# Turning the attention output on VectorE in 32x32 blocks instead of on TensorE

**Trace summary.** One profiled execution on the slowest core, in us unless ns is written; L12 is line 12 of the kernel. 1 busy time (PEld: TensorE's weight loads), 2 busy tenths in 40 slices (PEclk: granted clock), 3 DMA queues, 4 the chain that ended last, 5 costly groups with the idle time before them and its releaser, 6 DMA issues. The chain is left out here.

```text
span 2685.1 us, 43997 instructions
## 1 busy us (share of the span) xinstructions
PE 2625.7 (98%) x13890; PEld 1941.1 (72%) x13890; DVE 1793.5 (67%) x3213; ACT 1250.1 (47%) x2097; POOL 1348.5 (50%) x634
## 2 busy tenths in 40 slices
PE   7999999999999999999998899999999999999999
PEld 5666666666666666666663688888888888888887
DVE  6666666666666666666664776676666777766765
ACT  3565555655565555555654333323333333333233
POOL 1666666666666666666662234434443433344343
PEclk9999999999999999999998899999999999999999
DMA  6667666666666665766674301111111111111110
GB/s 144 100 87 107 101 101 86 106 100 101 86 100 100 99 100 84 108 101 101 86 139 160 117 25 52 35 47 51 51 51 51 51 47 46 33 47 35 50 32 32
DMA packets 114915, 211.44 MB, mean 79 GB/s; under 512 B 12408, under 2 KB 14508, under 8 KB 114876
## 3 DMA queue, kind: packets, MB, share of 16 engines
q1 hardware_dynamic: 78012, 143.81, 23.1%
q10 hardware_dynamic: 36864, 67.13, 18.9%
HBM read 74.87 MB, written 34.18 MB: 41 GB/s over the span
## 5 line engine op out<-in xcount | busy, mean ns | idle before, releaser
L805 ACT ACTIVATE probs<-exp_bank 128x512 f32<-128x512 f32 x1024 | 589.3, 597 | 503.4 <-PE exp_bank L549 431.7
L948 DVE TENSOR_REDUCE negmax<-max_bank 128x1 f32<-128x512 f32 x1024 | 680.9, 688 | 207.6 <-PE max_bank L534 206.0
L296 POOL TENSOR_TENSOR probs_sum<-probs_sum,probs 128x2048 f32<-128x2048 f32 x124 | 572.0, 4613 | 28.0 <-ACT probs L805 21.1
L296 POOL TENSOR_TENSOR probs_sum<-probs 128x2048 f32<-128x2048 f32 x63 | 289.3, 4592 | 497.1 <-ACT probs L805 497.1
L549 PE MATMUL exp_bank<-q_stack,k_stack 100*128 100x512 f32 x1024 | 423.4, 423 | 11.1 <-ACT probs L805 11.1
L534 PE MATMUL max_bank<-k_stack,q_stack 98*128 98x512 f32 x1024 | 417.2, 408 | 4.9 <-DVE negmax L948 2.5
L549 PEld LDWEIGHTS exp_bank<-q_stack,k_stack 100*128 100x128 f32 x1024 | 193.2, 189 | 136.3 <-ACT probs L805 52.5
L534 PEld LDWEIGHTS max_bank<-k_stack,q_stack 98*128 98x128 f32 x1024 | 192.7, 188 | 107.3 <-issue 54.4
L1613 POOL TENSOR_TENSOR sT_lo<-silu,sT_hi 128x512 fp32r<-128x512 f32 x124 | 167.6, 1372 | 172.7 <-DVE sT_hi L1731 172.7
L560 PE MATMUL y_bank<-probs,v_sb 128*32 128x512 f32 x2048 | 248.9, 604 | 0.0
L1358 PE MATMUL b_work<-ident,area 128*128 128x128 f32 x1536 | 190.9, 279 | 17.0 <-DVE area L1699 9.9
(11 more groups left out here) (209 smaller groups left out, 5328.2 us busy)
## 6 DMA issues: line engine op xcount, KB each, us to landing
q_stack<-q_stage ACTq DMA_DIRECT2D x128, 256.0 KB
k_stack<-k_stage ACTq DMA_DIRECT2D x128, 256.0 KB
x_sb<-in_x SPq DMA_DIRECT2D x16, 1024.0 KB, 5.4
q_stack<-q_stage SPq DMA_DIRECT2D x64, 256.0 KB
k_stack<-k_stage SPq DMA_DIRECT2D x64, 256.0 KB
yT_scratch<-y_stage SPq DMA_DIRECT2D x64, 256.0 KB
area<-yT_scratch SPq DMA_DIRECT2D x16, 1024.0 KB, 5.1
area<-in_x SPq DMA_DIRECT2D x64, 256.0 KB, 2.7
```

Source lines behind the costliest of these rows:

```text
L296: eng.tensor_tensor(probs_sum[:, :, :], so_far, probs[:, mt, :, :], ALU.add).then_inc(probs_added, 1)
L805: act.activation(probs[:, mt, j, :], exp_bank[k % 2][:, :], ACT.Exp).then_inc(exp_done, 1)
L948: dve.tensor_reduce(negmax[:, m:m + 1], max_bank[m % 2][:, :], AXX, ALU.max, negate=True).then_inc(max_done, 1)
```

**Starting point.**

- median of 3 runs: 2685.95 us (2684.89 to 2689.11)
- the profiled execution: 2686.92 us, span 2685.1 us
- TensorE busy: 2625.7 us, 98%
- VectorE busy: 1793.5 us, 67%
- ScalarE busy: 1250.1 us, 47%
- GpSimd busy: 1348.5 us, 50%
- TensorE transpositions of the second stage (line 1358): 1536 matmuls, 190.9 us
- DMA: 114,915 packets, 211.44 MB; 12,408 under 512 B, 14,508 under 2 KB

**Task.**

```python
# layer 0: softmax attention over positions, 16 heads of 32
att = softmax(einsum('bnhl,bmhl->bnmh', q, k) + mask, axis=2)
y = einsum('bnmh,bmhl->bnhl', att, v).reshape(B, T, D)
h = layer_norm(y) * w + b                       # then (1 + scale) and shift from the condition
x1 = x + silu(h * (1.0 + scale) + shift) @ out_w + out_b
# layer 1: linear attention, 8 heads of 64
xn = ln(x1)
q, k, v = xn @ Wq + bq, xn @ Wk + bk, xn @ Wv + bv
q, k = softmax(q, axis=-1), softmax(k, axis=1)
y = q @ (k.T @ v)                               # per head
out = x1 + silu(ln(y) * (1.0 + scale) + shift) @ W_out + b_out
```

**Change tried.** The scratch tensor of y gets another layout. The first stage's copy out of PSUM permutes blocks of 32 positions, and its stores write runs of 128 numbers where they wrote 512. The second stage loads a row with four DMAs of 32 partitions each, such that transposing every 32x32 block in place yields positions on the partitions. VectorE does that with four transposes of 128x512 from SBUF to SBUF, then divides by the sums in place; A leaves TensorE and the ring. The order of the ring gets four empty places ("-"), so tiles take other banks. The sums have a semaphore of their own and are turned by TensorE between V tiles 1 and 2. On VectorE, in the middle rows, the additions for M tiles 0 and 1 come ahead of normalising y0; on GpSimd two instead of three additions of bias_result come ahead of silu's low halves.

```diff
             def store_y(b, g):
-                sp.dma_start(yT_dram[b].rearrange("(j g l) t -> g j l t", j=HG, g=NG)[g], y_stage[:, g % 2, :]).then_inc(y_stored[g % 2], DMA)
+                sp.dma_start(yT_dram[b].rearrange("q j l g r -> g (j l) q r")[g],
+                             y_stage[:, g % 2, :].rearrange("p (q r) -> p q r", q=BLOCKS)).then_inc(y_stored[g % 2], DMA)
...
-                act.activation(y_stage[:, g % 2, :], y_bank[:, :], ACT.Copy).then_inc(y_read, 1)
+                act.activation(y_stage[:, g % 2, :].rearrange("p (q t a) -> p q t a", q=BLOCKS, t=TT),
+                               y_bank[:, :].rearrange("p (t q a) -> p q t a", t=TT, q=BLOCKS), ACT.Copy).then_inc(y_read, 1)
...
+        y_blocks = area0[:, 0, :]
+
+        def y_block(tt):
+            return y_blocks.rearrange("p (c t a) -> p c t a", c=D // BLOCK, t=TT)[:, :, tt, :]
...
-        ORDER = (tiles_of("KL") + [("V", 0), ("V", 1)] + tiles_of("A") + [("V", 2), ("V", 3)] + tiles_of("MSH")
+        START = tiles_of("SCX")
+        ORDER = (tiles_of("K") + [("-", 0), ("-", 1)] + tiles_of("LVM") + [("-", 2), ("-", 3)] + tiles_of("SH")
                  + [("Q", 0), ("Q", 1)] + tiles_of("C") + [("Q", 2), ("Q", 3)] + tiles_of("JXY"))
...
             def load_y(b):
-                sp.dma_start(yT_sb, yT_dram[b].rearrange("(g p) t -> p g t", p=P)).then_inc(y_in, DMA)
-                sp.dma_start(sums_sb[:, :], sums_dram[b]).then_inc(y_in, DMA)
+                for q in range(BLOCKS):
+                    at = slice(q * BLOCK, (q + 1) * BLOCK)
+                    sp.dma_start(y_blocks[at, :].rearrange("l (j r) -> l j r", j=HG), yT_dram[b][q].rearrange("j l g r -> l j (g r)")
+                                 ).then_inc(y_in, DMA)
+                sp.dma_start(sums_sb[:, :], sums_dram[b]).then_inc(sums_in, DMA)
...
-                V(kind, b, (0, 1))
+                V(kind, b, (0,))
+                if kind != "last":
+                    await_sums(b + 1)
+                V(kind, b, (1,))
...
                 if kind != "last":
-                    A(kind, b, b + 1)
+                    turn_sums()
                 V(kind, b, (2, 3))
...
-                bias_result(b, range(0, 3))
+                bias_result(b, range(0, 2))
                 if kind != "last":
                     low_of_silu(KT * (2 * b + 1))
-                bias_result(b, range(3, TT))
+                bias_result(b, range(2, TT))
...
             def A(kind, b, row):
+                def turn_blocks(tt):
+                    dve.transpose(yn[:, tt, :].rearrange("p (c l) -> p c l", l=BLOCK), y_block(tt)).then_inc(y_turned, 1)
+
+                def scale_heads(tt):
+                    dve.wait_ge(y_turned, TT * row + tt + 1)
+                    heads = yn[:, tt, :].rearrange("p (h l) -> p h l", h=H0)
+                    dve.tensor_tensor(heads, heads, rinv0[:, tt, :].unsqueeze(2).broadcast_to([P, H0, DH0]), ALU.mult
+                                      ).then_inc(y_scaled, 1)
+
+                def stats_of(tt):
+                    dve.wait_ge(y_scaled, TT * row + tt + 1)
+                    return dve.bn_stats(stats[:, tt, :], yn[:, tt, :])
+
+                dve.wait_ge(y_in, DMA * BLOCKS * (row + 1))
+                if kind == "mid":
+
+                    dve.wait_ge(work_full, use(kind, b, "L", TT - 1).full + 1)
+                turn_blocks(0)
                 dve.wait_ge(sums_turned, row + 1)
                 dve.reciprocal(rinv0[:, :, :], sums_bank[:, 0:TT * H0].rearrange("p (t h) -> p t h", t=TT)
                                ).then_inc(rinv0_done, 1)
+                turn_blocks(1)
                 dve.wait_ge(rinv0_done, row + 1)
-                normalised_heads(kind, b, "A",
-                                 lambda tt: rinv0[:, tt, :].unsqueeze(2).broadcast_to([P, H0, DH0]),
-                                 "p (h l) -> p h l", dict(h=H0), "y0", row)
+                scale_heads(0)
+                turn_blocks(2)
+                scale_heads(1)
+                stats_of(0)
+                turn_blocks(3)
+                scale_heads(2)
+                stats_of(1)
+                scale_heads(3)
+                stats_of(2)
+                stats_of(3).then_inc(ln_step["y0"], 1)
+                aggregate("y0", row)
...
                 add_row(kind, b, "V", 2, v_sb, rows["v"][:, :])
+                if kind == "mid":
+                    add_result(kind, b, b - 1, (0, 1))
                 if kind != "last":
                     normalise("y0", b + 1, yn, yn)
                 add_row(kind, b, "V", 3, v_sb, rows["v"][:, :])
                 if kind == "mid":
-                    add_result(kind, b, b - 1)
+                    add_result(kind, b, b - 1, (2, 3))
...
-    yT_dram = nc.dram_tensor("yT_scratch", (B, D, T), F32, kind="Internal").ap()
+    yT_dram = nc.dram_tensor("yT_scratch", (B, BLOCKS, HG, DH0, NG, TT * BLOCK), F32, kind="Internal").ap()
```

More of the change, by code:

```diff
@@ L17 @@
+from collections import namedtuple
 from contextlib import ExitStack
@@ L34 @@
 HG = P // DH0
+BLOCK = 32
+BLOCKS = P // BLOCK
 NG = KT
@@ L1173, in projection_phase @@
         const_set = sem("b_const_set")
-        y_in, mask_bias_in = sem("y_in"), sem("mask_bias_in")
+        y_in, sums_in, mask_bias_in = sem("y_in"), sem("sums_in"), sem("mask_bias_in")
+        y_turned, y_scaled = sem("y_turned"), sem("y_scaled")
         x_in, stored = ([sem(f"{n}{tt}") for tt in range(TT)] for n in ("b_x_in", "b_stored"))
@@ L1199, in projection_phase @@
         TILES = 4
-        ORDER = (tiles_of("KL") + [("V", 0), ("V", 1)] + tiles_of("A") + [("V", 2), ("V", 3)] + tiles_of("MSH")
+        START = tiles_of("SCX")
+        ORDER = (tiles_of("K") + [("-", 0), ("-", 1)] + tiles_of("LVM") + [("-", 2), ("-", 3)] + tiles_of("SH")
                  + [("Q", 0), ("Q", 1)] + tiles_of("C") + [("Q", 2), ("Q", 3)] + tiles_of("JXY"))
-        FIRST = "ASCX"
         LAST = (tiles_of("KLVHQJY") + [("M", 0), ("M", 1)] + [("end L", tile) for tile in range(TILES)]
@@ L1207, in order_of @@
         def order_of(kind):
+            if kind == "start":
+                return START
             if kind in ("last", "end"):
@@ L1210, in order_of, with counts @@
             return [u for u in ORDER if not (kind == "first" and u[0] in "LM")]
-        PER_ROW = len(ORDER)
-        assert PER_ROW % RING == 0
-        def use(kind, b, what, tile):
-            if kind == "start":
[L1218 to L1222, removed]
+        assert len(ORDER) % RING == 0
+        FIRST_AT = len(START)
+        ROW_AT = FIRST_AT + len(order_of("first")) - len(ORDER)
+        def counts(kind, at, tiles):
+            banks, full = [0] * RING, 0
+            for i, u in enumerate(order_of(kind)[:tiles]):
+                if u[0] != "-":
+                    banks[(at + i) % RING] += 1
+                    full += 1
+            return banks, full
+        START_READS, START_FULL = counts("start", 0, len(START))
+        FIRST_READS, FIRST_FULL = counts("first", FIRST_AT, len(ORDER))
+        ROW_READS, ROW_FULL = counts("mid", ROW_AT, len(ORDER))
+        Use = namedtuple("Use", "bank full reads")
+        def use(kind, b, what, tile):
+            order = order_of(kind)
+            n = order.index((f"end {what}" if kind == "end" else what, tile))
+            at = {"start": 0, "first": FIRST_AT}.get(kind, ROW_AT)
+            banks, full = counts(kind, at, n)
+            i = (at + n) % RING
+            if kind == "start":
+                return Use(i, full, banks[i])
+            full, reads = full + START_FULL, banks[i] + START_READS[i]
+            if kind == "first":
+                return Use(i, full, reads)
+            return Use(i, ROW_FULL * b + full + FIRST_FULL - ROW_FULL, ROW_READS[i] * b + reads + FIRST_READS[i] - ROW_READS[i])
         def bank(u):
-            return work_bank[u[0] % RING][:, :]
-        def reads(b, u):
-            return (PER_ROW // RING) * b + u[0] // RING
+            return work_bank[u.bank][:, :]
         def wait_read(eng, kind, b, what, tile):
             u = use(kind, b, what, tile)
-            eng.wait_ge(bank_read[u[0] % RING], reads(b, u) + 1)
+            eng.wait_ge(bank_read[u.bank], u.reads + 1)
         def wait_x1T(eng, kind, b):
@@ L1281, in _ @@
             load_weight("out1", out1_w)
-            sp.wait_ge(work_full, use("start", 0, "A", TT - 1)[1] + 1)
+            sp.wait_ge(y_turned, TT)
+            sp.wait_ge(sums_turned, 1)
             load_y(1)
@@ L1291, in iteration @@
                     if more:
-                        sp.wait_ge(work_full, use(kind, b, "A", TT - 1)[1] + 1)
+                        sp.wait_ge(y_turned, TT * (b + 2))
+                        sp.wait_ge(sums_turned, b + 2)
                         load_y(b + 2)
@@ L1322, in take @@
                 u = use(kind, b, what, tile)
-                if u[0] >= RING:
-                    pe.wait_ge(bank_read[u[0] % RING], reads(b, u))
+                if not (type(u.reads) is int and u.reads == 0):
```

(27 more changed lines are left out.)

**Estimate beforehand.** TensorE was taken to bound the second stage: 14 middle rows x 2.65 = 37 us saved, against about 5 us at the start and 1 us in the first stage, net 31 us less: 2655 us, range 2645 to 2671.

**Effect.** Run time went down by 1.3%.

The changed kernel takes 2652.53 us (median of 4 runs, 2650.28 to 2654.44) against 2685.42 us (2684.16 to 2689.11) of the kernel before, run beside it: ratio 0.9871, 95% interval 0.9859 to 0.9883, so 1.3% or 33 us less.

A forecast was written before the change was run, and what follows sets the result against it.

The forecast's parts named there:

- TensorE's share and the wait: Second stage, middle row: turning attention output and sums takes 3.05 us with a 0.41 us wait; about 2.65 us goes.
- The price of a block transpose: VectorE, second stage: four blockwise transposes of 128x512 estimated at 0.6 us each, 2.4 us a row.
- The stretch from the V additions to the variances: VectorE, middle row: work taking 6.1 us before the change was to take 2.4 us more, ending at 2050.8.
- VectorE would be early for S: Middle row: VectorE done at 2054.6, TensorE's last product tile full near 2055.7, so VectorE about 1.1 us early.
- The moved additions fill idle time: VectorE, middle row: the two product additions moved ahead of normalising, 1.9 us together, fall into idle time.
- GpSimd starts the low halves sooner: GpSimd, middle row: behind two additions rather than three it starts silu's low halves sooner, which the earlier start needs; no size.
- The way to slower: Block transposes of 2.2 us would make VectorE 5.3 us late per row, kernel about 2730 us; chance of slower 0.06.
- The costs at the start, 5 us: Start of second stage: four more VectorE steps, four loads for one and the first row cost about 5 us together.
- 1 us in the first stage: First stage: stores go in pieces of 512 bytes, for which 1 us was allowed.

**Why the prediction was right.**

The forecast was 2655 us, from 37 us saved in 14 middle rows and 6 us lost at the start and in the first stage; measured were 2652.53 us, 33 us less than before. **The main cause is that TensorE, which set the pace of each row with almost no gap, no longer makes the 16 transposes of the attention output and no longer waits for VectorE behind them: the row fell from 73.74 to 71.15 us.** Putting 16 transposes back on TensorE, with VectorE's turning kept, gave 1.72 of these 2.59 us back.

- **TensorE's share and the wait.** I read 2.24 us of work and 0.41 us of wait a row from the timeline, together 2.65. The kernel before, with only VectorE's two V additions moved ahead, took 73.08 us a row: the wait is 0.66 us, and the work 1.93. Each part was off by 0.3 us, in opposite ways, because the modelled end of the last matmul counts as work what was already waiting; the sum needed no such division and was 2.59.
- **The price of a block transpose.** I took 0.6 us as estimate, from other 128x512 steps; starts lie 0.63 us apart. The stretch from the V additions to the variances grew by 2.1 us, not 2.4; among other things, the step behind the reciprocal, now a transpose, starts 0.44 us after it and not 0.67.
- **VectorE would be early for S (the transposition of the normalised y) by 1.1 us.** It was, by 1.5 us in the row shown, so nothing was given back. But the room is smaller than that: with two block transposes a row made twice, 1.48 us more VectorE work cost 0.61 us a row, with all four made twice 2.99 us more cost 2.09, so the room is 0.9 us. I had looked at the start of S alone; its third and fourth tile wait for two product additions that VectorE makes after normalising, and its transposes and those of the next kind of tile stretched together from 3.65 to 4.12 us.
- **The moved additions fill idle time, and GpSimd starts the low halves sooner.** Right, but I gave this one clause, and it holds up the whole gain. With VectorE's product additions back behind normalising the row took 72.04 us, with a third addition of GpSimd ahead of the low halves 72.89, with both 76.84, and the kernel 2734.23 us, 1.7% over the kernel before. There TensorE stood 3.42 us in the row shown, 3.6 us on average, and then ran at 1.2 GHz for 3 us. The same two orders in the kernel before, with its transposes left on TensorE, changed nothing in total (2685.41 us).
- **The way to slower.** I named a dear block transpose. The way that was really close is another: VectorE's longer row delays the result stores, GpSimd waits for them in front of silu's first low half, ScalarE's fourth silu for that half's buffer, and TensorE for its bank. A kernel with the late additions, but with none of GpSimd's additions ahead, was at 71.34 us a row. That the forecast has no term for this way and still came out is due to the change, which already held both orders.
- **The costs at the start, 5 us, and 1 us in the first stage.** In the profiled pair 3.5 us were lost by the first attention product, and I had not divided the 5 us, so their closeness says little. 1.3 us is the first row, where S follows the first V tile after 21.56 us and not 20.28. There the turning costs 2.2 us and one GpSimd addition less beside normalising gives 0.9 back (3.80 us and not 4.75): in the kernel before with the two orders alone the distance is 19.35 us. 1.1 us is the later landing of the k weights, and 1.2 us lies between S and the attention product, 27.9 us against 26.7, where TensorE was granted 0.50 until at least 5 us after the first S transpose (1546 to 1548), and 1.00 from 3.3 us after it (1544 on) in the kernel before. No run ties these two to the change: the kernel with 16 transposes put back, with the same code up to there, starts its bias product at 1475.4, like the kernel before, and takes 26.7 us from S to the attention product. The first stage ended 0.3 us later, although its 64 stores were cut into four times as many pieces (114,915 packets became 141,027).

What stays open is how much of the start is due to loading y with four DMAs ahead of the weights; no run separated it.

**What to carry to other kernels.**

When one engine runs without gaps, work taken from it can show in full, but a chain on other engines that ended just in time before can now end late: list for each of its waits how early the releaser was, and follow the releaser's own waits (here stores, an addition, a buffer) before trusting the sum. Test the room with doubled work on the engine that takes over, since the slack at one wait isn't the slack of the row (1.5 against 0.9 us here). When a change comes with reorderings, run it without them and run them without it; here the two reorderings did nothing in the kernel before and decided between 1.3% faster and 1.7% slower in the changed one.

**What the hardware showed that I had not expected.**

- VectorE beside GpSimd. Two steps of VectorE with all inputs and outputs in SBUF slowed down while GpSimd worked. Normalising in the first row, with GpSimd's additions beside it (changed kernel), and without them (additions behind the low halves), on VectorE's timelines:

```profile
1539.18 3.79 DVE L1739 TENSOR_SCALAR area<-area,mv_y,rstd_y 128x512 f32<-128x512 f32 x4 [0.53 <-POOL rstd_y L1645]
```

```profile
1537.58 1.92 DVE L1739 TENSOR_SCALAR area<-area,mv_y,rstd_y 128x512 f32<-128x512 f32 x4 [0.53 <-POOL rstd_y L1645]
```

  The same four instructions, 3.79 against 1.92 us. And the four steps that make the low parts of out1's weights, with two inputs in SBUF each, took 2.49 us with GpSimd idle and 6.81 us when they were moved to where GpSimd works without a pause. The Trainium skill, SBUF — State Buffer, section "Who interferes with whom", says that a VectorE instruction in a two-port mode and GpSimd shut each other out for a whole instruction, and that a VectorE instruction with two SBUF inputs contends with a GpSimd instruction that reads SBUF; these two pairs agree with it in kind.
- A stand of TensorE of 3.42 us, in the kernel with both orders undone, cost more than itself: about 1.4 us on top, since the seven products behind it took 3.1 us, at their usual distance 1.7, at a granted clock of 0.50 (1.2 GHz). In the changed kernel the granted clock was 1.00 over its middle rows.
- The idle time listed in front of a TensorE instruction was less than the wait was worth: 0.41 us listed, 0.66 us gone when the wait was removed.
